# Sixteen and fourteen matrix products of constants per body, in the first and the last layer of a four-layer graph network

## The chip, the core and the metric

The kernel runs on one core of one Trainium2 chip. A core has five engines that run at the same time and wait for each other by semaphores only: TensorE (PE: matrix products, each preceded by a weight load, PEld), VectorE (DVE), ScalarE (ACT), GpSimd (POOL) and SyncE (SP). DMA engines move data between the chip's DRAM and SBUF; GpSimd issues the gathers by index here. PE writes only into PSUM, which has eight banks. The metric is the device time of one execution, in microseconds (us).

## The reference, cut to what matters

Four graph layers run one after the other over 3125 nodes and 103125 edges (50000 random pairs in both directions, and a loop at each node). The first and the last are the ones that the change touches:

```python
def _L0_gnn_ref(entity_emb, edge_emb, q_w, k_w, edge_index, edge_type, ...):   # first layer, 3 hops
    agg = entity_emb
    for _ in range(3):
        h = agg[head]; t = agg[tail]; rel = edge_emb[edge_type]        # 64 kinds of edge
        att = jnp.sum((h @ q_w) * jnp.tanh(rel * t @ k_w), axis=1)
        w = softmax of att over the edges of one head
        agg = segment_sum(w[:, None] * rel * t, head) / count, then normalised to length 1
        out = out + agg + entity_emb

def _L3_gnn_ref(ent_emb, rel_emb, neigh_w, src, dst, rel_id):          # last layer, 474 kinds of edge
    comp = ent_emb[src] + rel_emb[rel_id]
    score = jnp.sum(comp * ent_emb[dst], axis=-1)
    norm = softmax of score over the edges of one dst
    neigh = segment_sum(comp * norm[:, None], dst)
    return jnp.tanh(neigh @ neigh_w)
```

## The kernel before, in words

The edges are first grouped by their node and the nodes are ranked by degree, so that 128 nodes make a block (25 blocks) and every node of a block has nearly the same number of edges. The edges of a block are then handled in **bodies**: a body is 8 slots of 128 edges, one edge per node and slot, cut into two halves of 4 slots (k = 0 and 1). One hop of the first layer has 106 bodies, and there are three hops; the last layer has 116 bodies.

Every engine runs its own loop over the bodies, written out by hand; no scheduler moves anything. What orders the engines among each other is semaphores.

*First layer* (`attention_over_relations`). Per body, GpSimd gathers 8 times 128 rows (L936, `gather_all`), four per half; before each half it waits until the vector engine has used the rows that lay in the same place two bodies ago (`rows_used`, which is also `message_ready`). DVE makes one-hot rows of the edges' kinds (`kinds`, L1717, tile `hot`). PE turns them (`turn_kinds`, L1526, into `hotT_ps`), ACT copies them to SBUF (`move_kinds`, L1585), and PE multiplies them with the table of relations (`relations`, L1537, into `rel_ps`). DVE multiplies a half of the gathered rows with it (`messages`, L1726). PE turns the message (`rights`, L1545), ACT copies it (`move_messages`, L1590), PE multiplies it with `k_w` (L1551), ACT takes the tanh (L1602), DVE scores it (`score`, L1068), ACT takes exponentials and weighs (L1081, L1606), DVE sums (L1734). PE's loop at L1569 takes these in a fixed order: kinds of the body after the next, then for each half the message's turn and product (`rights`) and the relations (`relations`). In the trace's names `left_turned_ps` holds the turned messages and `left_product_ps` their products, since these banks are shared with a projection. DVE's order in a body is: one-hot rows, message half 0, sum, scores, message half 1.

*Last layer* (`composed_attention`). GpSimd gathers in the same way. PE spreads the kinds over the partitions (`widen_kinds`, L2499, into `line_ps`), ACT copies that line (L2546), DVE compares it with the kinds (`hots`, L2611), and PE multiplies the one-hot tiles with the relations in three bf16 parts (`relations`, L2510: 48 products per half, 96 per body, into `rel_ps`). DVE adds the result to the gathered rows (`compose`, L2622), half by half; GpSimd's next gathers wait for that. PE's loop is at L2519.

PE executes its program strictly in order, so a product stands in line behind all that is written ahead of it, whatever it waits for.

Of the kernel before, what the change touches and what calls it, by code (L numbers as in the profile page):

```python
# [5 lines left out]
P = 128  # L6
# [22 lines left out]
class Shapes:  # L29
    def __init__(self, nodes, edges, tiles):  # L30
        self.nodes = nodes
        self.blocks = -(-nodes // P)
        self.rows = self.blocks * P
        self.dummy = self.rows
        self.tiles = tiles
        self.filled = -(-edges // P)
        self.steps = tiles // S
        self.chunks = CHUNKS
        self.stored = 16 * self.blocks
        self.bits = (self.rows - 1).bit_length()  # L40
        self.bodies = tiles * P // S + self.blocks
        assert 2 * self.bodies < 1 << HALF_BITS and self.bodies < 1 << 31 - HALF_BITS


def one_line(eng, begin, end):
# [1378 lines left out]
def attention_over_relations(nc, top, z, c, a, x, h, res, work):  # L1424
# [4 lines left out]
    with ExitStack() as ctx:  # L1429
# [52 lines left out]
        messageT_ps = proj.turned_ps  # L1482
        right_ps = proj.product_ps
        rel_ps = ctx.enter_context(nc.psum_tensor("rel_ps", [P, S, P], F32))

        with nc.Block() as block:

# [30 lines left out]
            def _(pe):  # L1518
# [11 lines left out]
                def relations(m, k):  # L1530


                    pe.wait_ge(hotT_moved, m + 2)
                    for j in range(H // 2):
                        pair = slice(k * H + 2 * j, k * H + 2 * j + 2)
                        for t in range(3):
                            mm = pe.matmul(rel_ps[:, pair, :].rearrange("p s d -> p (s d)"), hotT[:, k * (H // 2) + j, :],  # L1537
                                           parts[:, t, :, :].rearrange("p s d -> p (s d)"), start=(t == 0), stop=(t == 2))
                    mm.then_inc(rel_ready[k], 1)
# [15 lines left out]
                with pe.Fori(0, HOPS) as hop:  # L1555
                    n, m = pe.snap(hop * (all_bodies + 1)), pe.snap(hop * (all_bodies + 2))
                    for k in range(HALVES):

                        pe.wait_ge(right_out[k], n + 1)
                    proj.tensor(pe, hop, lambda b, _: state[:, b + 1, :], lambda _: q_w[:, :], c.ident[:, :],  # L1560
                                lambda many: hop * SLOTS + (many + 1))
                    turn_kinds(m)
                    for k in range(HALVES):
                        relations(m, k)
                    turn_kinds(m + 1)
                    for k in range(HALVES):
                        rights(n, k)
                        relations(m + 1, k)
                    with one_line(pe, 0, all_bodies) as i:  # L1569
                        turn_kinds(m + i + 2)  # L1570
                        for k in range(HALVES):
                            rights(n + i + 1, k)
                            relations(m + i + 2, k)

            @block.scalar
            def _(act):
# [852 lines left out]
def composed_attention(nc, top, z, c, a, x, h, res, work, out):  # L2429
# [6 lines left out]
    with ExitStack() as ctx:  # L2436
# [35 lines left out]
        with ExitStack() as banks, nc.Block() as block:  # L2472
            line_ps = banks.enter_context(nc.psum_tensor("line_ps", [P, S, P], F32))
            rel_ps = banks.enter_context(nc.psum_tensor("rel3_ps", [P, S, D], F32))

            @block.sync
            def _(sp):
# [13 lines left out]
            def _(pe):  # L2491
# [25 lines left out]
                        relations(m, k)  # L2517
                widen_kinds(2)
                with one_line(pe, 0, all_bodies) as i:  # L2519
                    widen_kinds(i + 3)  # L2520
                    for k in range(HALVES):
                        relations(i + 2, k)

# [196 lines left out]
def program(nc, z, a, out):  # L2720
    with ExitStack() as ctx:
# [10 lines left out]
        earlier, zero = sb("earlier", [P, H, P], BF16), sb("zero", [P, D])  # L2732
        ones = sb("ones", [P, P])
        c = Common()
        c.iota_row, c.iota_col, c.iota_rb, c.zero = iota_row, iota_col, iota_rb, zero
        c.ident, c.ident_b = sb("ident", [P, P]), sb("ident_b", [P, P], BF16)
        c.other_deg = sb("other_deg", [P, NB])
        c.natural_deg = sb("natural_deg", [P, 2, NB])
# [131 lines left out]
```

## Time and profile before

| | |
|---|---|
| median of 3 runs | 12366.72 us (12334.18 to 12369.54) |
| the profiled execution | 12370.81 us, its span 12369.0 us |
| busy share of the span | PE 54%, weight loads 42%, DVE 60%, ACT 44%, POOL 50% |
| mean granted TensorE clock | 0.724 of full speed |
| first layer, 2785 to 7540 us of the span | 4755 us |
| last layer, 10690 to 12369 us of the span | 1679 us |

How to read it: busy shares are averages over stages that have different limits, so the two layers are looked at by themselves. The granted clock is 0.5 or 1.0 at any instant (1.2 or 2.4 GHz); a value between is a mean over time. The profile gives a matmul's start, and its end is modelled. In the view by windows the engines stand in the order PE, PEld, DVE, ACT, POOL, each with its busy time and its number of instructions; the granted clock, the DMA share and GB/s follow. A wait is shown behind the instruction that waited, with what released it. A releaser that is called DMA with the name of a tile of another stage (as `logs<-pair_logs`) means only that the semaphore's number had been used there before.

### The profile page before, as it was taken

To read this page: it belongs to the slowest core of one execution; us is meant where nothing else is said; L and a number is where in the kernel's file an instruction comes from. 1 tells how busy PE (TensorE), PEld (TensorE's weight loads), DVE (VectorE), ACT (ScalarE), POOL (GpSimd) and SP (SyncE) were. 2 spreads that over 40 slices of the span, in tenths; PEclk is the share of its full clock that TensorE was granted. 3 is DMA by queue.
4 is the path that set the end of the run, shared out by engine and by line. 5 is a ranking of instruction groups with operands and counts; after the bars stand their busy time and mean duration, and the time that the engine had idled before them with its cause. 6 is when DMAs were issued, how large, how long until landed. Compare 5 with 4: busy or idle time off the path is not lost. (4 is left out here: it accounts for less than half of the span.)

```text
span 12369.0 us, 212741 instructions
## 1 busy us (share of the span) xinstructions
PE 6676.3 (54%) x62098; PEld 5198.2 (42%) x62099; DVE 7367.2 (60%) x20819; ACT 5458.7 (44%) x11558; POOL 6156.9 (50%) x5470
## 2 busy tenths in 40 slices
PE   3222238544454454444444445876777877466665
PEld 2222126433343343333333334554555543455554
DVE  8222288555555545555455556987988961455555
ACT  2000020344554545545454454986887950233333
POOL 1666600215554555555555553874775841555554
PEclk8555555566766677667776667998999998677777
DMA  1000001351111111111111111211111245211111
GB/s 28 21 21 21 12 24 62 116 186 37 37 36 34 37 37 38 35 36 37 36 39 35 36 36 39 59 52 41 50 53 47 55 132 204 37 37 37 37 37 37
DMA packets 409945, 616.13 MB, mean 50 GB/s; under 512 B 266423, under 2 KB 323345, under 8 KB 386089
## 3 DMA queue, kind: packets, MB, share of 16 engines
q0 software_dynamic: 183568, 368.87, 11.7%
q1 hardware_dynamic: 158736, 160.31, 4.0%
q10 hardware_dynamic: 67497, 85.32, 2.0%
q8 instruction: 54, 0.88, 0.0%
q14 instruction: 90, 0.74, 0.0%
HBM read 510.99 MB, written 104.71 MB: 50 GB/s over the span
## 5 line engine op out<-in xcount | busy, mean ns | idle before, releaser
L936 POOL DMA_INDIRECT l_land<-table,l_words x2624 | 2528.7, 964 | 2244.4 <-DVE message L1726 867.8
L1551 PE MATMUL left_product_ps<-k_w,messageT 128*128 128x128 f32 x5136 | 1061.2, 370 | 1944.0 <-ACT messageT L1590 1152.8
L1551 PEld LDWEIGHTS left_product_ps<-k_w,messageT 128*128 128x128 f32 x5136 | 902.3, 264 | 2141.9 <-ACT messageT L1590 1310.2
L1952 POOL DMA_INDIRECT ell<-gat_stage_pay,gat_stage_at x806 | 1566.7, 1944 | 257.9 <-issue 245.3
L2510 PE MATMUL rel_ps<-relation_parts,hot 128*128 128x128 bf16 x11328 | 1026.3, 258 | 679.2 <-issue 666.0
L2510 PEld LDWEIGHTS rel_ps<-relation_parts,hot 128*128 128x128 bf16 x11328 | 896.0, 119 | 794.9 <-issue 781.7
L936 POOL DMA_INDIRECT l_land<-table_l,l_words x848 | 816.1, 962 | 714.9 <-DVE message L1726 432.9
L2047 ACT COPY gat_probT<-gat_ps 128x512 f32<-128x512 f32 (+1 forms) x2100 | 1020.0, 553 | 173.5 <-PE gat_ps L1992 92.1
L252 POOL DMA_INDIRECT ell<-pay,position x806 | 794.9, 986 | 507.9 <-issue 259.2
L1726 DVE TENSOR_TENSOR message<-l_land,rel_ps 128x512 f32<-128x512 f32 x642 | 438.3, 683 | 1002.7 <-PE rel_ps L1537 451.4
L1606 ACT ACTIVATE weighed<-kept,l_prob 128x128 f32 x3120 | 988.0, 390 | 67.8 <-issue 36.2
L1590 ACT COPY messageT<-left_turned_ps 128x512 f32<-128x512 f32 x642 | 375.4, 585 | 1057.9 <-DMA perm<-perm_dram 392.1
L1068 DVE CUSTOM_DVE_ANT_0 product<-right,left_now 128x128 f32<-128x128 f32 x3120 | 701.6, 285 | 136.1 <-issue 116.9
L1537 PE MATMUL rel_ps<-relation_parts,hotT 128*128 128x256 bf16 x3888 | 766.4, 354 | 2.0 <-ACT hotT L1585 1.4
L1998 PE MATMUL gat_ps<-gat_probT,h 128*32 128x128 f32 x15000 | 726.5, 284 | 66.5 <-issue 46.1
L1734 DVE TENSOR_REDUCE part<-weighed 128x128 f32<-128x1024 f32 x393 | 748.4, 1904 | 0.9 <-issue 0.9
L1992 PE MATMUL gat_ps<-ident,gat_logit 128*128 128x128 f32 x3750 | 586.1, 289 | 244.7 <-ACT gat_logit L2039 228.4
L353 ACT CAST coarse<-count (+1 forms) x34 | 40.5, 1192 | 1510.4 <-DVE count L496 1510.4
L1992 PE MATMUL gat_ps<-ident,work 128*128 128x128 f32 x3750 | 581.9, 286 | 181.4 <-ACT work L2039 154.1
L1081 ACT ACTIVATE l_prob<-l_shifted,l_fall 128x9 f32<-128x9 f32 x506 | 153.7, 304 | 1126.3 <-DVE l_fall L1075 1014.9
L289 PE MATMUL match_ps<-loT 128*128 128x128 f16 x1632 | 247.6, 307 | 730.2 <-DVE loT L534 378.7
L1992 PEld LDWEIGHTS gat_ps<-ident,gat_logit 128*128 128x128 f32 x3750 | 414.7, 143 | 412.0 <-ACT gat_logit L2039 258.2
(365 smaller groups left out, 15459.7 us busy)
## 6 DMA issues: line engine op xcount, KB each, us to landing
gcn_edges<-counts SPq DMA_DIRECT2D x50, 1600.0 KB
rows<-low_dram SPq DMA_DIRECT2D x34, 1536.0 KB
l_land<-table,l_words POOLq DMA_INDIRECT x2624
counts<-pair_turned_sb ACTq DMA_DIRECT2D x12, 3200.0 KB
logs<-pair_logs ACTq DMA_DIRECT2D x12, 3200.0 KB, 18.2
l_land<-table_l,l_words POOLq DMA_INDIRECT x848
ell<-pay,position POOLq DMA_INDIRECT x806
ell<-gat_stage_pay,gat_stage_at POOLq DMA_INDIRECT x806
```

Source lines behind the costliest of these rows:

```text
L252: pool.indirect_dma_start(c.ells[0][:, :], bass.IndirectOffsetOnAxis(ap=position[:, 0, t:t + 1], axis=0), pay[:, t, :], None).then_inc(pla ...
L936: pool.indirect_dma_start(self.land[:, p, s, :], None, table[:, :], bass.IndirectOffsetOnAxis(ap=self.words[:, p, s, 0:1], axis=0)).then_i ...
L1068: return self.nc.vector.tensor_tensor_reduce(product, rows, own, op0=ALU.mult, op1=ALU.add, scale=-1.0, scalar=0.0, accum_out=self.fall[:, ...
L1537: mm = pe.matmul(rel_ps[:, pair, :].rearrange("p s d -> p (s d)"), hotT[:, k * (H // 2) + j, :], parts[:, t, :, :].rearrange("p s d -> p ( ...
L1551: mm = pe.matmul(right_ps[:, k * H + j, :], messageT[:, k, j, :], k_w[:, :], start=True, stop=True)
L1606: last = nc.scalar.activation(weighed[:, s, :], kept[:, bass.ds(n % 2, 1), s, :].rearrange("p a d -> p (a d)"), ACT.Copy, scale=soft.prob[ ...
L1734: V.tensor_reduce(part[:, :], weighed[:, :, :].rearrange("p s f -> p f s"), AX.X, ALU.add)
L1952: pool.indirect_dma_start(c.ells[1][:, :], bass.IndirectOffsetOnAxis(ap=stage_at[n % 2][:, t:t + 1], axis=0), stage_pay[n % 2][:, t, :], N ...
L1992: mm = pe.transpose(ps[:, q % 4, r * P:(r + 1) * P], logit[t % 2][:, j * P:(j + 1) * P], c.ident[:, :])
L1998: mm = pe.matmul(ps[C * r:C * (r + 1), 4 + t % 2, 0:P], xs[:, 4 * q + r, t * C:(t + 1) * C], probT[:, q % 4 * 4 + r, :], start=(q == 0), s ...
L2047: nc.scalar.copy(probT[:, q % 4 * 4:q % 4 * 4 + rows_of(q), :].rearrange("p r d -> p (r d)"), ps[:, q % 4, 0:rows_of(q) * P]).then_inc(mov ...
L2510: mm = pe.matmul(rel_ps[:, k * H + s, :], hot[:, k, g, s, :], parts[:, g, t, :], start=(g == 0 and t == 0), stop=(g == PARTS - 1 and t == 2))
```

## The change

PE's loops in the two layers get products of two constant tiles: the bf16 identity times `earlier` (a 128 x 512 bf16 tile of zeros and ones from the start of the program). Each writes a whole PSUM bank, `spare_ps`, that nothing reads, waits for nothing and tells nobody. In the first layer ten stand behind the relations of half 0 and six behind those of half 1. In the last layer seven stand ahead of `widen_kinds` and seven behind it. No other engine's program changes.

```diff
--- before.py
+++ after.py
@@ -40,6 +40,12 @@
         self.bits = (self.rows - 1).bit_length()
         self.bodies = tiles * P // S + self.blocks
         assert 2 * self.bodies < 1 << HALF_BITS and self.bodies < 1 << 31 - HALF_BITS
+
+
+def stay_warm(pe, spare, c, many):
+
+    for _ in range(many):
+        pe.matmul(spare[:, :], c.ident_b[:, :], c.earlier[:, :, :].rearrange("p h e -> p (h e)"), start=True, stop=True)
 
 
 def one_line(eng, begin, end):
@@ -1482,6 +1488,7 @@
         messageT_ps = proj.turned_ps
         right_ps = proj.product_ps
         rel_ps = ctx.enter_context(nc.psum_tensor("rel_ps", [P, S, P], F32))
+        spare_ps = ctx.enter_context(nc.psum_tensor("spare_ps", [P, H * P], F32))
 
         with nc.Block() as block:
 
@@ -1571,6 +1578,7 @@
                         for k in range(HALVES):
                             rights(n + i + 1, k)
                             relations(m + i + 2, k)
+                            stay_warm(pe, spare_ps, c, 6 if k else 10)
 
             @block.scalar
             def _(act):
@@ -2472,6 +2480,7 @@
         with ExitStack() as banks, nc.Block() as block:
             line_ps = banks.enter_context(nc.psum_tensor("line_ps", [P, S, P], F32))
             rel_ps = banks.enter_context(nc.psum_tensor("rel3_ps", [P, S, D], F32))
+            spare_ps = banks.enter_context(nc.psum_tensor("spare3_ps", [P, H * P], F32))
 
             @block.sync
             def _(sp):
@@ -2517,7 +2526,9 @@
                         relations(m, k)
                 widen_kinds(2)
                 with one_line(pe, 0, all_bodies) as i:
+                    stay_warm(pe, spare_ps, c, 7)
                     widen_kinds(i + 3)
+                    stay_warm(pe, spare_ps, c, 7)
                     for k in range(HALVES):
                         relations(i + 2, k)
 
@@ -2732,7 +2743,7 @@
         earlier, zero = sb("earlier", [P, H, P], BF16), sb("zero", [P, D])
         ones = sb("ones", [P, P])
         c = Common()
-        c.iota_row, c.iota_col, c.iota_rb, c.zero = iota_row, iota_col, iota_rb, zero
+        c.iota_row, c.iota_col, c.iota_rb, c.zero, c.earlier = iota_row, iota_col, iota_rb, zero, earlier
         c.ident, c.ident_b = sb("ident", [P, P]), sb("ident_b", [P, P], BF16)
         c.other_deg = sb("other_deg", [P, NB])
         c.natural_deg = sb("natural_deg", [P, 2, NB])
```

In PE's program, the loop of the first layer over the bodies was this (one pass; a row is an instruction, with its output, its inputs and its size):

```order
L1526 MATMUL hotT_ps<-ident_b,hot 128x128 x4
L1543 ISA
L1545 MATMUL left_turned_ps<-ident,message 128x128 x4
L1547 REGISTER_ALU
L1551 MATMUL left_product_ps<-k_w,messageT 128x128 x4
L1533 REGISTER_ALU
L1537 MATMUL rel_ps<-relation_parts,hotT 128x256 x6
L1545 MATMUL left_turned_ps<-ident,message 128x128 x4
L1551 MATMUL left_product_ps<-k_w,messageT 128x128 x4
L1537 MATMUL rel_ps<-relation_parts,hotT 128x256 x6
L1569 REGISTER_ALU
```

and is now this (lines moved by seven, the helper is L48):

```order
L1533 MATMUL hotT_ps<-ident_b,hot 128x128 x4
L1550 ISA
L1552 MATMUL left_turned_ps<-ident,message 128x128 x4
L1554 REGISTER_ALU
L1558 MATMUL left_product_ps<-k_w,messageT 128x128 x4
L1540 REGISTER_ALU
L1544 MATMUL rel_ps<-relation_parts,hotT 128x256 x6
L48 MATMUL spare_ps<-earlier,ident_b 128x512 x10
L1552 MATMUL left_turned_ps<-ident,message 128x128 x4
L1558 MATMUL left_product_ps<-k_w,messageT 128x128 x4
L1544 MATMUL rel_ps<-relation_parts,hotT 128x256 x6
L48 MATMUL spare_ps<-earlier,ident_b 128x512 x6
```

The ten products stand between the relations of half 0 and the turn of half 1's message; the six are the last of a pass, ahead of the next pass's turn of the kinds. In the last layer PE's loop was:

```order
L2519 UNCONDITIONAL_BRANCH
L2519 ISA
L2499 MATMUL line_ps<-ident_b,kind_b 128x128 x8
L2505 REGISTER_ALU
L2510 MATMUL rel_ps<-relation_parts,hot 128x128 x96
L2519 REGISTER_ALU
L2519 COMPARE_AND_BRANCH
```

and is now:

```order
L2528 UNCONDITIONAL_BRANCH
L48 MATMUL spare_ps<-earlier,ident_b 128x512 x7
L2505 REGISTER_ALU
L2508 MATMUL line_ps<-ident_b,kind_b 128x128 x8
L48 MATMUL spare_ps<-earlier,ident_b 128x512 x7
L2514 REGISTER_ALU
L2519 MATMUL rel_ps<-relation_parts,hot 128x128 x96
L2528 REGISTER_ALU
L2528 COMPARE_AND_BRANCH
```

All fourteen stand ahead of the 96 products of relations of their pass, seven of them ahead of `line_ps`.

## Rows read from the trace of the kernel before

**Rows 1.** Page, part 5: group, count | busy us, mean ns | idle before, ended by.

```profile
L936 POOL DMA_INDIRECT l_land<-table,l_words x2624 | 2528.7, 964 | 2244.4 <-DVE message L1726 867.8
```

**Rows 2.** Windows, first layer, graph attention, last layer: stretch, length, busy (count) by engine, PEclk, DMA.

```profile
2785.00:7540.00 4755.00, 2283.44 (x12996) 1856.96 (x12996) 2563.21 (x11383) 2364.44 (x5872) 2488.10 (x2579) 0.69 0.14 36
7540.00:10170.00 2630.00, 1945.51 (x23653) 1385.65 (x23654) 2250.80 (x1448) 2050.77 (x3650) 1723.41 (x906) 0.93 0.20 56
10690.00:12369.00 1679.00, 1007.79 (x11673) 897.08 (x11673) 933.96 (x4160) 547.66 (x1338) 862.75 (x894) 0.74 0.18 37
```

**Rows 3.** Lines, first layer (columns as in group 1).

```profile
L936 POOL DMA_INDIRECT l_land<-table_l,l_words x848 | 816.1, 962 | 714.9 <-DVE message L1726 432.9 <-issue 280.1 <-remote 1.8
...
L1726 DVE TENSOR_TENSOR message<-l_land,rel_ps 128x512 f32<-128x512 f32 x640 | 436.9, 683 | 999.4 <-PE rel_ps L1537 451.4 <-DMA other_deg<-degree_dram,perm 450.2 <-issue 94.2
...
L1585 ACT COPY hotT<-hotT_ps 128x512 bf16<-128x512 bf16 x322 | 187.3, 582 | 624.6 <-DMA logs<-pair_logs 463.5 <-issue 93.2 <-PE hotT_ps L1526 67.8
```

**Rows 4.** Timeline, first layer, one body: start us, length, instructions [idle before, releaser].

```profile
4468.63 0.94 POOL L936 DMA_INDIRECT l_land<-table_l,l_words  x1 [3.29 <-DVE message L1726]
...
4473.88 0.82 PE L1537 MATMUL rel_ps<-relation_parts,hotT 128*128 128x256 bf16 x6
...
4474.54 0.39 PE L1526 MATMUL hotT_ps<-ident_b,hot 128*128 128x128 bf16 x4
...
4477.48 0.97 POOL L936 DMA_INDIRECT l_land<-table_l,l_words  x1 [0.30 <-issue]
...
4480.06 0.59 ACT L1585 COPY hotT<-hotT_ps 128x512 bf16<-128x512 bf16 x1 [4.57 <-DMA logs<-pair_logs]
...
4480.14 0.69 DVE L1726 TENSOR_TENSOR message<-l_land,rel_ps 128x512 f32<-128x512 f32 x1 [0.37 <-issue]
...
4481.19 2.07 PE L1551 MATMUL left_product_ps<-k_w,messageT 128*128 128x128 f32 x8 [5.82 <-ACT messageT L1590]
...
4481.61 0.94 POOL L936 DMA_INDIRECT l_land<-table_l,l_words  x1 [3.17 <-DVE message L1726]
...
4483.05 1.49 PE L1537 MATMUL rel_ps<-relation_parts,hotT 128*128 128x256 bf16 x6
...
4484.33 1.06 PE L1545 MATMUL left_turned_ps<-ident,message 128*128 128x128 f32 x4
...
4484.76 0.69 DVE L1726 TENSOR_TENSOR message<-l_land,rel_ps 128x512 f32<-128x512 f32 x1 [3.11 <-PE rel_ps L1537]
```

**Rows 5.** Timeline, last layer, one body: TensorE and GpSimd.

```profile
11006.73 1.08 POOL L936 DMA_INDIRECT l_land<-table,l_words  x1 [3.58 <-DVE comp L2622]
...
11008.65 0.61 PE L2499 MATMUL line_ps<-ident_b,kind_b 128*128 128x128 bf16 x8
...
11009.09 2.15 PE L2510 MATMUL rel_ps<-relation_parts,hot 128*128 128x128 bf16 x35
...
11012.42 0.22 PE L2510 MATMUL rel_ps<-relation_parts,hot 128*128 128x128 bf16 x1 [1.17 <-issue]
...
11015.70 0.94 POOL L936 DMA_INDIRECT l_land<-table,l_words  x1 [0.30 <-issue]
...
11018.14 4.07 PE L2510 MATMUL rel_ps<-relation_parts,hot 128*128 128x128 bf16 x37 [0.47 <-issue]
...
11020.80 1.08 POOL L936 DMA_INDIRECT l_land<-table,l_words  x1 [4.16 <-DVE comp L2622]
```

**Rows 6.** Windows, the same body of the last layer, and a stretch of the grouping stage.

```profile
11006.73:11011.70 4.97, 4.52 (x65) 4.34 (x63) 2.95 (x10) 1.63 (x3) 3.92 (x4) 0.83 0.14 40
11011.70:11018.12 6.42, 1.50 (x6) 0.47 (x6) 3.62 (x23) 0.93 (x4) 3.86 (x4) 0.77 0.27 47
11018.12:11025.14 7.02, 7.00 (x91) 6.92 (x91) 2.38 (x7) 2.44 (x8) 3.42 (x4) 0.72 0.16 26
557.00:592.00 35.00, 0.86 (x9) 0.62 (x9) 1.65 (x2) 0.00 (x0) 26.38 (x28) 0.50 0.02 1
```

**Rows 7.** Source, L1537 in the first layer: duration ns min/median/max, first and last start.

```profile
L1537 PE MATMUL rel_ps<-relation_parts,hotT x3870: 272/421/421, 2803.3 to 7533.2; 128*128 128x256 bf16 x194
```

## The prediction

> **What bounds the kernel now.** I read the windows by stage first. The reader is to see there that the first layer takes 4755 us with PE busy 48%, DVE 54%, ACT 50%, POOL 52%, at a granted clock of 0.69, and the last layer 1679 us with PE busy 60%, at 0.74; graph attention, where PE has dense work, has 0.93 [rows 2]. No engine is full, so each layer goes round a loop of waits. Next the groups: GpSimd sat idle 714.9 us in one hop of the first layer, 432.9 us of it until a message of DVE, while its 848 gathers took 816.1 us; DVE's messages waited 451.4 us for `rel_ps` of PE, and ACT's copies of `hotT` sat idle 624.6 us, most of it put down to a semaphore's former user [rows 3]. 848 gathers are 106 bodies a hop; the 2624 of the other table less two hops leave 928, 116 bodies in the last layer [rows 1, 3].
>
> Then the timeline of one body, which carries this prediction. In the last layer GpSimd gathers eight times without a break from 11006.73 to 11016.64. PE runs 8 and then 35 products at full pace (35 in 2.15 us, 0.057 us apart), and then stalls without waiting for anybody: six products in 6.42 us. At 11018.14, 1.50 us behind the last gather's end, it goes on with 37 in 4.07 us (0.107 us apart, the lower clock), and the next gathers start at 11020.80 [rows 5, 6]. So during a long run of gathers PE gets its instructions through at about one product a microsecond, after 65 products or so that still pass [rows 6]; on reading along the layer I find this in nearly every body. A stretch of 35 us in the grouping stage shows 28 gathers beside 9 products [rows 6]. In the first layer the same stall shows in completions: the turn of the kinds is over at 4474.93 by its modelled end, and ACT, which waits for it alone, starts at 4480.06, 5.1 us later and 1.6 us behind the last of eight gathers; DVE's message starts 0.08 us after that, and GpSimd's next gathers at 4481.61 [rows 4]. A body of this kind takes 12.98 us (4468.63 to 4481.61), one of the last layer 14.07.
>
> The loop is thus: gathers (10 us), 1.5 us until PE is released, what PE still has to do before DVE can free a half, gathers again. PE's line-up after the release is on the path, and PE's idle time lies mostly in the stall, where it cannot use it. In the last layer PE is busy 7.00 of the 7.02 us after the release [rows 6]: it waits for nothing there.
>
> The Trainium skill (Perfetto Trace Analysis, section on the tensor engine instruction) says that the profiler estimates a matmul's end from its size and does not observe it. By that rule the 5.1 us may be work and not a late message; the order of the loop is the same either way.
>
> **The change part by part.** It removes and moves nothing on other engines; it adds 16 x 318 products in the first layer (3 x 106 bodies) and 14 x 116 in the last.
>
> *Price of a product.* No row has bf16 products of 512 columns. Those of 256 columns: six in 0.82 us, 0.11 us apart at full clock, and six in 1.49, 0.21 apart at half [rows 4]; in both the last one's own length is taken off, 0.27 and 0.42 us, the shortest and the longest of the line [rows 7], and the rest divided by five. Bounds: the same as 256 columns, 0.11, or twice that, 0.22, at full clock, and 0.21 or 0.43 at half. I take twice, as the 128-column products of the last layer are half of the 256-column ones, 0.057 against 0.11 [rows 4, 5].
>
> *The ten, first layer.* They stand behind the relations of half 0 and ahead of the turn of half 1's message. Behind the release PE runs product, relations, turn without a gap: 4481.19, 4483.05, 4484.33 [rows 4]. The turn of half 1 comes 10 x 0.22 = 2.2 us later (4.3 at half clock), then its copy, product and relations, which DVE needs for a later message, and GpSimd for its gathers. I take 2.2 us in full. If GpSimd hid them, the cost would be 0; bounds 0 and 4.3.
>
> *The six, first layer.* 1.3 us (2.6) ahead of the next turn of the kinds. What hides them is DVE's sum and scores, which come before it needs these results, and the stall itself; I take 0. Without the cover: 1.3 to 2.6.
>
> *What a faster clock gives back there.* After the release product, relations and turn run at half clock: 2.07, 1.49 and 1.06 us, 4.62 together. The relations take 0.82 for 1.49 at full clock [rows 4], 0.55 of it; for the three that is 2.08 us less. The clock is at half for 62% of the layer (0.69 is 0.38 full and 0.62 half). The products raise it only where PE can execute, not in the stall, so I take a fifth of 2.08, 0.4 us; bounds 0 and 2.08 x 0.62 = 1.3.
>
> First layer: (2.2 + 0 - 0.4) x 318 = +572 us. Bounds: (0 - 1.3) x 318 = -413 and (4.3 + 2.6) x 318 = +2194.
>
> *The fourteen, last layer.* They stand ahead of the relations. If what passes before the stall is a count (65 products), fourteen products of relations are left over behind the release: 14 x 0.057 to 0.107 = 0.8 to 1.5 us, I take 1.1. The fourteen take 3.1 us, so the stall is shorter by as much and lets some three products fewer pass: 0.3 us. Sum 1.4 x 116 = +162 us. If the stall begins at a time instead (5 us behind the first gather), 3.1 us of front work is lost, and nearly all of half 0's 48 products is left over, some 40 x 0.107 = 4.3 us: +500 us. Below, a full clock for 96 products would give 96 x 0.05 x 0.52 = 2.5 us back: -290 us, or with the 1.4 paid, -128.
>
> Sum against the profiled execution, 12370.8 us, of which 12369.0 is the span: 12370.8 + 572 + 162 = 13105 us. That execution lies 4 us above the median of the runs; I predict 13100.
>
> **The rivals.**
> 1. *The clock pays* (faster). Both layers run at 0.69 and 0.74, a stage with dense work at 0.93 [rows 2]: PE is kept at half clock by gaps, and products in the gaps lift it. For: PE's work behind the release is on the path, and it is at half clock there. Against: the longest gap is the stall, which admits one product a microsecond. With the products hidden and half of the two gains: 12371 - (413 + 290) / 2 = 12020 us. It decides if PE's true idle time falls where the products stand. The Trainium skill (TensorE: Matmul & The Clock Gate, section on why this matters for your kernels) states this as a rule: keep TensorE busy continuously to get and hold the higher clock. The trace agrees on the two levels and on 0.93 in the dense stage.
> 2. *Hidden*. The products fit where PE waits for DVE, and the clock in the loop stays. For: GpSimd's ten microseconds a body are a floor, and PE is idle half of the first layer. Against: rows 6, where it is not idle after the release. 12370 to 12450 us.
> 3. *All in line* (slower by more). The ten and the six are on the path at a clock between, (2.2 + 1.3) x 318 = 1113, and the last layer loses by time, 500: 13980 us. For it: a later half breaks the run of eight gathers in two, each with its own 1.5 us behind it.
> 4. That the change does nothing is excluded by PE's program, where all products stand in the loops.
>
> **How the numbers follow.** Forecast 0.62, its own range 12600 to 13600; rival 1 0.12; rival 2 0.14; rival 3 0.12. The range that should hold 8 in 10 leaves out rival 1, most of rival 2's part near zero and the far end of rival 3: 12400 to 13900. A measurement of this kernel tells about 0.3% (37 us) from no change. Faster: rival 1, 0.12. Same: 0.06 of rival 2. Slower: the rest, 0.82.
>
> **What would show it.** Right: the first layer takes about 5330 us and the last about 1840; the time from a run of gathers' start to the next is longer by 1.5 to 2 us in both; PE's products of constants in the last layer at full pace ahead of the stall, and 20 to 30 products of relations between the release and the next gathers where there are some ten now; DVE's wait for `rel_ps` of PE grows; GpSimd's idle time until a message of DVE grows by about the whole loss. The granted clock rises, to about 0.8 in both, and does not pay. Wrong: the stall behind the gathers is gone or shorter with the higher clock; the ten at a price of 0.11 us; the next gathers start as soon as now behind the release; or a loss in another stage, where nothing was changed.

## The result, and the profile after

The kernel after took 12997.04 us (median of 9 runs, 12977.68 to 13060.69) beside 12383.36 us for the kernel before on the same chip (10 runs): ratio 1.0505, 95% interval 1.0484 to 1.0526. It is slower by some 615 us. The forecast was 13100 us, range 12400 to 13900.

The profiled execution of after has a span of 13034.1 us, 665 us above that of before. Windows from the first to the last message of the first layer, and from the first to the last `comp` of the last layer (columns as in [rows 2]), of before:

```profile
2773.20:7529.30 4756.10, 2286.41 (x13004) 1859.24 (x13004) 2559.96 (x11373) 2361.70 (x5862) 2497.07 (x2588) 0.69 0.14 36
10587.30:12300.00 1712.70, 1047.20 (x12072) 932.54 (x12072) 965.82 (x4336) 566.48 (x1392) 891.32 (x923) 0.74 0.19 37
```

and of after:

```profile
2782.60:8073.50 5290.90, 3237.52 (x18070) 2186.78 (x18071) 2567.22 (x11371) 2352.96 (x5862) 2468.60 (x2588) 0.81 0.13 33
11115.90:12962.20 1846.30, 1351.45 (x13676) 1070.99 (x13677) 965.58 (x4337) 565.47 (x1393) 890.07 (x923) 0.82 0.17 34
```

The first layer is longer by 534.8 us and the last by 133.6, 668 together, which is the whole difference of 665 (3 us of it fall elsewhere). The busy time of DVE, ACT and POOL is as before; only PE has more, and the granted clock went from 0.69 to 0.81 and from 0.74 to 0.82. A higher clock and a longer time stand in the same row. The profiled execution lies 39 us above the median of after, so the layer differences are a little too large for the 615 us of the medians.

The page's groups of after that answer to [rows 1, 3], and the products of constants:

```profile
L942 POOL DMA_INDIRECT l_land<-table,l_words x2624 | 2508.3, 956 | 2760.7 <-DVE message L1734 1280.0
...
L48 PE MATMUL spare_ps<-earlier,ident_b 128*128 128x512 bf16 x6712 | 1766.4, 410 | 0.0
...
L942 POOL DMA_INDIRECT l_land<-table_l,l_words x848 | 806.7, 951 | 888.0 <-DVE message L1734 618.4
...
L1092 DVE CUSTOM_DVE_ANT_0 l_spent<-l_prob,l_mass 128x9 f32<-128x9 f32 x509 | 86.2, 169 | 1364.4 <-ACT weighed L1614 780.8
...
L1734 DVE TENSOR_TENSOR message<-l_land,rel_ps 128x512 f32<-128x512 f32 x642 | 438.4, 683 | 488.7 <-PE rel_ps L1544 271.7
```

GpSimd's idle time grew by 516.3 us ahead of one table's gathers and by 173.1 ahead of the other's, 689 together against 665 of span: the loss is gathers that start later. DVE's wait shows elsewhere than I said: its idle time ahead of `message` fell from 999.4 us to 488.7, and 1364.4 stand ahead of `l_spent`, which waits for ACT's weighing, where before had 528.8.

One body of the last layer, timeline of TensorE and GpSimd:

```profile
11341.59 1.09 POOL L942 DMA_INDIRECT l_land<-table,l_words  x1 [3.40 <-DVE comp L2633]
...
11343.28 2.83 PE L48 MATMUL spare_ps<-earlier,ident_b 128*128 128x512 bf16 x7
...
11346.39 1.67 PE L48 MATMUL spare_ps<-earlier,ident_b 128*128 128x512 bf16 x7
...
11347.90 1.67 PE L2519 MATMUL rel_ps<-relation_parts,hot 128*128 128x128 bf16 x27
...
11350.48 0.94 POOL L942 DMA_INDIRECT l_land<-table,l_words  x1 [0.30 <-issue]
...
11352.99 4.69 PE L2519 MATMUL rel_ps<-relation_parts,hot 128*128 128x128 bf16 x57 [0.51 <-issue]
...
11356.82 1.08 POOL L942 DMA_INDIRECT l_land<-table,l_words  x1 [5.39 <-DVE comp L2633]
```

and the windows of that body: until the stall, the stall, and from the release to the next gathers.

```profile
11341.59:11350.10 8.51, 7.98 (x67) 5.39 (x66) 4.84 (x16) 1.64 (x3) 6.68 (x7) 0.76 0.17 47
11350.10:11352.98 2.88, 0.65 (x3) 0.20 (x3) 1.81 (x19) 0.00 (x0) 1.02 (x2) 0.90 0.16 46
11352.98:11356.82 3.84, 3.83 (x45) 3.84 (x46) 1.47 (x5) 3.37 (x10) 0.00 (x1) 0.63 0.02 2
```

67 products pass ahead of the stall where [rows 6] have 65, but in 8.51 us instead of 4.97, and fourteen of them are products of constants. The stall ends 1.57 us behind the last gather (11351.42). The products that were passed over stand behind it, at 0.63 of the clock. Such numbers are counted in the traces, here and below; a run of gathers goes on as long as less than 1.7 us lie between one gather and the next. Over the layer, in runs of eight gathers, the median number that passes is 65 before and 66 after.

The median time from the run's end to the next gathers is 4.83 us before and 5.35 after, but a median hides the loss here. The mean went from 4.7 to 6.0 us, and the mean number of products between the run's end and the next gathers from 33 to 50. After has two kinds of runs: in 40 of 104 the next gathers come in under 5 us, behind 23 products (median), and in 45 they come after 7 to 10 us, behind 79; before has 1 of 102 of the second kind. One stretch of each kind from the release to the next gathers, in windows of after:

```profile
11418.13:11420.35 2.22, 2.22 (x22) 2.22 (x23) 1.47 (x5) 0.62 (x1) 0.00 (x0) 0.50 1.13 48
11446.14:11452.72 6.58, 6.58 (x73) 6.58 (x74) 3.98 (x27) 2.54 (x7) 0.00 (x0) 0.60 0.03 3
```

### The profile page after: what moved, and what is told of

It is laid out like the page before. It is cut to its first block and busy times, and to the rows that moved or that the text cites. A ratio compares the mean times of both kernels' runs of the same rounds, so it can differ in the third digit from the quotient of the medians.

```text
span 13034.1 us, 226281 instructions
## 1 busy us (share of the span) xinstructions
PE 7931.7 (61%) x68810; PEld 5664.1 (43%) x68811; DVE 7372.7 (57%) x20819; ACT 5448.6 (42%) x11558; POOL 6133.3 (47%) x5470
## 5 line engine op out<-in xcount | busy, mean ns | idle before, releaser
L1558 PE MATMUL left_product_ps<-k_w,messageT 128*128 128x128 f32 x5136 | 946.7, 341 | 1642.6 <-ACT messageT L1598 1467.1
L48 PE MATMUL spare_ps<-earlier,ident_b 128*128 128x512 bf16 x6712 | 1766.4, 410 | 0.0
L1558 PEld LDWEIGHTS left_product_ps<-k_w,messageT 128*128 128x128 f32 x5136 | 800.4, 238 | 1807.6 <-ACT messageT L1598 1590.8
L2519 PE MATMUL rel_ps<-relation_parts,hot 128*128 128x128 bf16 x11328 | 982.3, 256 | 513.8 <-issue 507.2
L48 PEld LDWEIGHTS spare_ps<-earlier,ident_b 128*128 128x128 bf16 x6712 | 708.3, 107 | 751.2 <-issue 226.4
L1092 DVE CUSTOM_DVE_ANT_0 l_spent<-l_prob,l_mass 128x9 f32<-128x9 f32 x509 | 86.2, 169 | 1364.4 <-ACT weighed L1614 780.8
L1734 DVE TENSOR_TENSOR message<-l_land,rel_ps 128x512 f32<-128x512 f32 x642 | 438.4, 683 | 488.7 <-PE rel_ps L1544 271.7
L1544 PE MATMUL rel_ps<-relation_parts,hotT 128*128 128x256 bf16 x3888 | 688.4, 327 | 2.0 <-issue 1.4
```

Of the source, the lines that this page charges most:

```text
L48: pe.matmul(spare[:, :], c.ident_b[:, :], c.earlier[:, :, :].rearrange("p h e -> p (h e)"), start=True, stop=True)
L1558: mm = pe.matmul(right_ps[:, k * H + j, :], messageT[:, k, j, :], k_w[:, :], start=True, stop=True)
L2519: mm = pe.matmul(rel_ps[:, k * H + s, :], hot[:, k, g, s, :], parts[:, g, t, :], start=(g == 0 and t == 0), stop=(g == PARTS - 1 and t == 2))
```

## The experiments

Ratios are to the kernel before on the same chip. They ran on three chips, none of them that of the result; before took 12414.0 us on the first (products in one layer, narrow products, relations first), 12467.7 on the second (half of the gathers, fewer instructions) and 12761.1 on the third. Layer times are from the profiled execution, first to last start of `message` and of `comp`. The only trace of before is from the chip of the result (4756 and 1713 us), so a layer's difference to it crosses chips. The untouched layers of the first two runs tell how much that is: 19 us in the first layer and 4 in the last.

**One layer at a time.** From after, the products of the other layer's loop taken out:

```diff
# last layer's products out
-                    stay_warm(pe, spare_ps, c, 7)
                     widen_kinds(i + 3)
-                    stay_warm(pe, spare_ps, c, 7)
# first layer's products out
-                            stay_warm(pe, spare_ps, c, 6 if k else 10)
```

> The sixteen products of the first layer alone, none in the last. Theory (the ten stand in PE's line behind the release, on the path): the first layer takes as long as in the kernel with all thirty, 5290 us, the last as long as before, 1713; 12383 + 535 = 12920 us. Rival (the two layers disturb each other, by a clock that one's load takes from the other): the last layer differs from 1713 by more than 20 us, and the total by more than that from 12920. Rival that the clock pays: below 12383.

> The fourteen products of the last layer alone, none in the first. Theory (fourteen products of relations more are left over behind the release): the last layer at 1847 us, +134; 12383 + 134 = 12517 us, first layer as before at 4757. Rival (the loss in the last layer is of something that the first layer's products leave behind): 12383, no change.

Measured: first layer only 12937.91 us, ratio 1.0420 (1.0393 to 1.0447), layers 5248 and 1717 us (this profiled execution lies 96 us below the median). Last layer only 12542.36 us, ratio 1.0090 (1.0062 to 1.0118), layers 4775 and 1843. Each layer's loss comes with its own products, and the two add up to 1.051.

**The same count, hardly any columns.**

```diff
-        pe.matmul(spare[:, :], c.ident_b[:, :], c.earlier[:, :, :].rearrange("p h e -> p (h e)"), start=True, stop=True)
+        pe.matmul(spare[:, 0:8], c.ident_b[:, :], c.earlier[:, 0, 0:8], start=True, stop=True)
```

> All thirty products stay, but each is 8 columns wide instead of 512 (its output is 8 columns of the bank that nothing reads). Theory (columns, so PE's time, on the path in the first layer; the count in the last): first layer +0.3 to 0.6 us a body for ten short ones, 100 to 190 us; last layer still about +130 us, since fourteen instructions take fourteen of the some 65 that pass ahead of the stall; 12610 to 12700 us. Rival A (number of instructions counts in both layers, since in the stall each one passes at about 1 us): first layer as with wide ones, 12950 to 13000. Rival B (time counts in both, the stall begins at a time and not at a count): the last layer below +40, 12400 to 12550 in all. The clock should fall back to about 0.70 and 0.74.

Measured 12925.01 us, ratio 1.0391 (1.0357 to 1.0425). Windows over the two layers:

```profile
11050.40:12859.90 1809.50, 1107.99 (x13696) 967.91 (x13696) 965.37 (x4336) 564.12 (x1392) 889.48 (x923) 0.74 0.19 35
2777.10:7970.60 5193.50, 2492.99 (x18067) 2069.87 (x18068) 2562.06 (x11373) 2363.60 (x5862) 2465.76 (x2588) 0.67 0.14 33
```

+437 us in the first layer of the 535 that the wide ones cost, +97 of 134 in the last. By the medians of this one chip: 511 us in all, of the 652 that the wide ones of the two layers cost apart. A narrow product follows the one before it by 0.025 us, a wide one by 0.216 us at full clock and 0.427 at half (starts in the trace), so sixteen narrow ones are 0.4 us of PE a body and cost 1.37. My theory said 100 to 190 us for the first layer and fell there; rival A came nearest, with 12950 to 13000. Most of the cost stays when the columns are nearly gone, in both layers. So most of it goes by instructions and not by PE's time; whether by their number or by their place, this run does not tell.

How it costs in the first layer is seen in two runs of sixteen gathers that begin alike. Before (timeline, PE, ACT and GpSimd; the run is 3538.88 to 3560.03):

```profile
3538.88 0.94 POOL L936 DMA_INDIRECT l_land<-table,l_words  x1 [11.68 <-DVE message L1726]
...
3549.57 0.95 PE L1545 MATMUL left_turned_ps<-ident,message 128*128 128x128 f32 x4
3550.61 0.59 ACT L1585 COPY hotT<-hotT_ps 128x512 bf16<-128x512 bf16 x1 [1.90 <-PE hotT_ps L1526]
...
3554.18 0.59 ACT L1590 COPY messageT<-left_turned_ps 128x512 f32<-128x512 f32 x1 [2.99 <-DMA perm<-perm_dram]
3554.82 2.07 PE L1551 MATMUL left_product_ps<-k_w,messageT 128*128 128x128 f32 x8 [4.29 <-issue]
...
3557.96 1.06 PE L1545 MATMUL left_turned_ps<-ident,message 128*128 128x128 f32 x4
...
3562.19 0.59 ACT L1590 COPY messageT<-left_turned_ps 128x512 f32<-128x512 f32 x1 [5.25 <-DMA pair_x_now<-in_x,perm]
...
3563.79 0.94 POOL L936 DMA_INDIRECT l_land<-table,l_words  x1 [3.75 <-DVE message L1726]
```

With narrow products (the run is 4392.10 to 4412.85):

```profile
4392.10 0.94 POOL L942 DMA_INDIRECT l_land<-table,l_words  x1 [7.67 <-DVE message L1734]
...
4397.43 0.46 PE L48 MATMUL spare_ps<-earlier,ident_b 128*128 128x8 bf16 x10
...
4401.16 0.29 PE L48 MATMUL spare_ps<-earlier,ident_b 128*128 128x8 bf16 x6
4401.32 0.38 PE L1533 MATMUL hotT_ps<-ident_b,hot 128*128 128x128 bf16 x4
4401.54 0.61 PE L1552 MATMUL left_turned_ps<-ident,message 128*128 128x128 f32 x4
...
4415.24 0.58 ACT L1593 COPY hotT<-hotT_ps 128x512 bf16<-128x512 bf16 x1 [13.12 <-DMA logs<-pair_logs]
...
4416.36 2.07 PE L1558 MATMUL left_product_ps<-k_w,messageT 128*128 128x128 f32 x8 [14.22 <-ACT messageT L1598]
...
4421.31 0.94 POOL L942 DMA_INDIRECT l_land<-table,l_words  x1 [8.47 <-DVE message L1734]
```

By the end of the gathers 58 products have started in the first, 40 of them ahead of a pause of 4.3 us, and 56 in the second, of which sixteen are of constants. So before gets one half further (product, relations, turn) while the gathers run; with the products of constants that half is left over, and the next gathers come 8.47 us behind the run instead of 3.75. PE was done early in the second (4402.2), and ACT got the word 13 us later, 2.4 us behind the last gather. The loss is a step: a half is inside the run or behind it. Of the runs of sixteen, 48 of 77 in before have under 5 us behind them and 7 have 7 to 10; with narrow products 0 and 65 of 65. ACT's idle time ahead of the copy of `hotT` went from 624.6 us [rows 3] to 1179, the sum of its releasers.

The rhythm of after, with wide products, is another one, and the two runs do not explain it. It has 15 runs of sixteen (13 with 7 to 10 us behind them), 92 of twelve, 81 of eight and 88 of four; before has 77, 51, 25 and 61. There are 314 runs in all with 1986 us between them, against 253 with 1413: the gathers are broken off more often, and the mean time behind a run is 6.3 us instead of 5.6. What of this comes from the columns and what from the count was not separated.

**Relations ahead of the product.** From before, no products of constants; PE fills its wait for ACT's copy.

```diff
                         for k in range(HALVES):
-                            rights(n + i + 1, k)
+                            turn_message(n + i + 1, k)
                             relations(m + i + 2, k)
+                            products(n + i + 1, k)
```

> From the kernel before, no products of constants: in the first layer PE makes the relations between a message's turn and its product with k_w, so that it has work while ACT copies the turned message, and the relations are there earlier. Theory (what PE does behind the release sets DVE's message and by that the gathers): relations earlier by the product (1.1 us at full clock, 2.07 at half) at each half, of which half or so counts: 0.5 to 1 us a body x 318, 12070 to 12230 us. Rival (hidden, since DVE is late for other reasons): 12340 to 12420. Rival on the other side (the product comes later by the relations' 0.8 to 1.5 us, and with it tanh, score and weights, for which DVE waits): 12500 to 12700.

Measured 12291.57 us, ratio 0.9898 (0.9876 to 0.9920): faster, by 122 us where about 150 to 310 were expected (12070 to 12230 beside 12383). First layer 4668 us. 120 runs of sixteen gathers instead of 77, and 82 of them with under 5 us behind. PE's idle time ahead of `left_product_ps` fell from 1937.3 to 1131.5 us (lines, 2785 to 7500 us of either):

```profile
L1559 PE MATMUL left_product_ps<-k_w,messageT 128*128 128x128 f32 x5128 | 1030.1, 365 | 1131.5 <-ACT messageT L1599 762.9 <-issue 367.7
```

**Half of the gathers.** From before and from after:

```diff
+        self.nc.vector.memset(self.land[:, :, :, :], 1.0)
...
-                for s in range(h * H, (h + 1) * H):
+                for s in range(h * H, h * H + FEW_ROWS):      # FEW_ROWS = 2
                     pool.indirect_dma_start(
```

> From the kernel before: in both layers only two of the four gathers of each half are made, and the rows of the other two are left at 1.0, so the output isn't the reference's. PE's program is untouched. Theory (PE's stall belongs to a long run of gathers and to the number of products that fit into it): a run of a body is 5 us long; stalls of PE are shorter, 1 to 3 us instead of 6, and end 1.5 us behind the last gather as before; the last layer's body falls from 14.7 to 9 to 11 us. Rival (the stall is PE's own, by its loop's return or its wait): PE's stall stays 5 to 6 us a body, and the body falls by less than 2 us.

> As the run before it (two of four gathers of each half, output not the reference's), with the thirty products of constants. Theory (an instruction costs because it must come in during or behind a run of gathers, 0.1 us or so each when released, and up to 1 us within the stall): the products cost less than the 535 and 134 us that they cost beside the full gathers, unless PE is full; the last layer's body is then PE's 104 + 14 instructions, 9 to 11 us at 0.22 us for each of the fourteen. Rival (the products cost their columns and PE is in line): +3.1 us a body in the last, +360 us, and +3.5 us in the first, +1100.

Measured, one run each: 10626.73 and 10959.99 us. One body of the last layer without the products, windows as above:

```profile
9661.92:9666.15 4.23, 3.78 (x56) 3.66 (x54) 3.30 (x10) 3.27 (x8) 3.28 (x4) 0.84 0.14 33
9666.15:9667.62 1.47, 0.43 (x2) 0.10 (x1) 1.10 (x4) 0.00 (x0) 0.64 (x1) 1.00 0.29 72
9667.62:9671.50 3.88, 3.73 (x64) 3.58 (x64) 3.54 (x25) 1.53 (x6) 0.00 (x1) 1.00 0.05 8
```

The stall is 1.47 us instead of 6.42 and ends 0.85 us behind the last of the four gathers (9666.79), and the median body is 8.6 us, a little less than the 9 to 11 expected. The stall belongs to the run of gathers; nothing in PE's program was changed. Whether it belongs to GpSimd's issuing or to the traffic that follows is not separated: the last packet of the gathers' DMA queue ends 1.2 us behind the last gather (median of the last layer, before), about when PE is released. With the products the last layer is 1170 us instead of 1128 (+43, at a granted clock of 0.99 instead of 0.90), the first 3878 instead of 3554 (+324). So with short runs the products are cheaper in both layers, and still do not gain. Each is one execution.

**Fewer instructions in the last layer.** From before; one f32 product instead of three bf16 parts:

```diff
-                            for t in range(3):
-                                mm = pe.matmul(rel_ps[:, k * H + s, :], hot[:, k, g, s, :], parts[:, g, t, :],
-                                               start=(g == 0 and t == 0), stop=(g == PARTS - 1 and t == 2))
+                            mm = pe.matmul(rel_ps[:, k * H + s, :], hot[:, k, g, s, :], relation[:, g, :],
+                                           start=(g == 0), stop=(g == PARTS - 1))
```

> From the kernel before: in the last layer PE takes the relations in one f32 product for each slot and group of kinds instead of three bf16 ones, so 32 products a body instead of 96, with the one-hot tiles in f32. The time of PE stays about as it is: an f32 product of 128 columns took 0.26 us at half clock in the timeline of the kernel before, three bf16 ones 0.32. Theory (the number of PE's instructions in a run of gathers counts; some 62 to 65 pass ahead of the stall in four kernels): 40 a body pass without a stall, the body falls from 14.7 by 2 to 2.5 us, 230 to 290 us, 12090 to 12150 beside 12383. Rival A (PE's time counts): within 40 us of before. Rival B (slower: DVE's eight f32 one-hot rows take up to twice 0.36 us, 2.9 us a body more, on the path): up to +330, 12700.

Measured 12381.85 us, ratio 0.9915 (0.9895 to 0.9934): -106 us by the ratio, -86 by the medians, half or less of what I gave. Window and one run of twelve gathers:

```profile
10721.50:12351.70 1630.20, 1138.43 (x8360) 1089.27 (x8360) 1077.21 (x4337) 552.13 (x1393) 951.21 (x923) 0.82 0.21 38
```

```profile
10974.36 1.23 POOL L936 DMA_INDIRECT l_land<-table,l_words  x1 [2.51 <-DVE comp L2613]
10975.22 7.41 PE L2508 MATMUL rel_ps<-relation,hot 128*128 128x128 f32 x64 [1.04 <-DVE hot L2602]
...
10982.47 0.61 PE L2498 MATMUL line_ps<-ident_b,kind_b 128*128 128x128 bf16 x8
...
10984.83 1.38 PE L2508 MATMUL rel_ps<-relation,hot 128*128 128x128 f32 x10 [1.75 <-DVE hot L2602]
10986.94 0.27 PE L2508 MATMUL rel_ps<-relation,hot 128*128 128x128 f32 x1 [0.73 <-issue]
```

Each f32 product with this weight is two in the trace, so the body has 72, not the 40 that I reckoned, against 104. PE is busy longer (1138 us against 1047) and the layer is shorter by 82 us; a price by PE's time would have made it longer. (The next run, on the same chip with this layer untouched, has 1731 us, so the gain there is some 100.) DVE's one-hot rows are in f32 here too, so it is not the instructions alone that changed. 82 products pass here ahead of the stall, in 12.6 us; the median in stalled runs of twelve is 75. The number is thus not fixed: it is 62 to 66, by medians, in five kernels whose stall begins 4.5 to 6.3 us into a run of eight, and grows a little in longer ones.

**The same in the first layer.**

```diff
-                        for t in range(3):
-                            mm = pe.matmul(... hotT[...], parts[:, t, :, :] ..., start=(t == 0), stop=(t == 2))
+                        mm = pe.matmul(... hotT[...], parts[:, :, :] ..., start=True, stop=True)
```

> From the kernel before: in the first layer the relations of a half are two f32 products of 256 columns instead of six bf16 ones, 24 products a body instead of 32, at about the same time of PE. Theory (number of instructions): two bodies, a run of sixteen gathers, need 48 instead of 64 products, so the stall of the second body goes; the idle time between runs of gathers, 1477 us in all, falls by 200 to 400 us: 12000 to 12180. It also says what one product less is worth: the narrow ones cost 437 us for 16 x 318, 0.086 us each, so 8 x 318 fewer save at least 219 us. Rival (PE's time): two f32 products of 256 columns at 0.4 to 0.5 us each against six of 0.21 to 0.11: within 60 us of before. Slower if f32 copies by ACT take longer on the path: +0.1 to 0.3 us x 318, up to +95.

Measured 12481.83 us, ratio 1.0000 (0.9984 to 1.0017): no gain, a miss of the count's theory, by which 200 to 400 us should have gone. A half has four instructions for six, not two, and they take longer, 891.7 us in the three hops (window 2785 to 7500) against 754.5:

```profile
L1534 PE MATMUL rel_ps<-relation_parts,hotT 128*128 128x256 f32 x2521 | 891.7, 491 | 1.4 <-issue 1.4
```

Four instructions fewer a body and 0.4 us more of PE behind the release at half clock, at each half, fit a sum near zero, but this run changed two things at once and does not prove it.

**Where the products stand in the first layer.** From after, without the last layer's: the ten alone, the six alone, and from before three between each message's turn and the wait for its copy.

```diff
# ten alone
+                            if not k:
+                                stay_warm(pe, spare_ps, c, 10)
# six alone
+                            if k:
+                                stay_warm(pe, spare_ps, c, 6)
# three at each half, instead of both
                     mm.then_inc(messageT_ready[k], 1)
+                    stay_warm(pe, spare_ps, c, 3)
                     pe.wait_ge(messageT_moved[k], n + 1)
```

> In the first layer only the ten products behind the relations of half 0, none of the six, and none in the last layer. My prediction's split (the ten on the path, the six hidden): the first layer at 5250 to 5290 us, as with all sixteen; ratio to before 1.042. Rival, the count (each instruction the same, 10 of 16 of the loss of the sixteen alone, about 510 us): +320 us, ratio 1.026.

> In the first layer only the six products behind the relations of half 1, none of the ten, and none in the last layer. My prediction's split: no loss, within 30 us of before, or a gain of up to 100 by the clock. Rival, the count: 6 of 16 of about 510 us, +190 us, ratio 1.015.

> In the first layer three products of constants at each half, six a body, between the turn of the message and its product with k_w, where PE waits for ACT's copy of the turned message in any case (about 0.6 us); none in the last layer. Theory of PE's time: three at 0.216 us fit the wait at full clock, so 0 to +60 us, and the clock may pay, down to -100. Theory of the count (each instruction costs about 0.09 us a body wherever it stands): 6 x 0.086 x 318 = +164 us, ratio 1.013.

Measured, all on the third chip: ten 12798.36 us, ratio 1.0040 (1.0023 to 1.0057); six 12901.25, 1.0123 (1.0093 to 1.0153); three at each half 12758.50, 1.0001 (0.9985 to 1.0018). By the medians the six cost 140 us and the ten 37, the reverse of my split. A price for each instruction fails as well: it gave 320 us for the ten, 190 for the six and 164 for the three at each half, which cost nothing. What an instruction costs in the first layer goes by its place. The place shows in ACT's idle time ahead of `hotT`, for the six and for the ten (lines, 2800 to 8000 us):

```profile
L1594 ACT COPY hotT<-hotT_ps 128x512 bf16<-128x512 bf16 x321 | 186.6, 581 | 1697.7 <-DMA logs<-pair_logs 1502.7 <-issue 117.0 <-PE hotT_ps L1533 78.0
```

```profile
L1594 ACT COPY hotT<-hotT_ps 128x512 bf16<-128x512 bf16 x324 | 188.0, 580 | 650.6 <-DMA logs<-pair_logs 623.8 <-issue 20.0 <-PE hotT_ps L1533 6.8
```

The six stand just ahead of the turn of the kinds, and with them alone it is cut off by the stall: 66 of 68 runs of sixteen have 7 to 10 us behind them. The number of products that get through is not fixed. Take the runs of sixteen in whose last 4 us PE starts nothing. In most of them PE had started 40 products since the run's first gather in before (18 of 24), 45 with the six (65 of 67), 48 with three at each half (60 of 68) and 56 with narrow ones (all 65); with f32 relations it is 36 (22 of 42). The place is the same each time: behind the turn of half 0's message, where PE next has to wait for ACT's copy. The other 53 of the 77 runs of before get past this place in time.

The ten break these long runs up instead (one of sixteen is left, 153 of eight), with 5.2 us behind the median run of eight.

These ratios can't be added to those of the first chip. Before is slower by 347 us on the third chip. What comes ahead of the first layer took some 30 us more there in all kernels, and the last layer some 30, so nearly 290 us lie by subtraction in its first layer (an estimate: some 5030 to 5080 us, by the chip it is compared with). The three-at-each-half kernel, as fast as before there, has 62 of 70 runs of sixteen with 7 to 10 us behind them. That before itself runs in the longer rhythm on that chip is the likely reading; no trace of it there was taken, so it is not shown, nor is what in the chip makes it. If it is so, the prices of the ten, the six and the three are prices beside a kernel that is cut off already, and are likely larger on the first chip.

**Both gains.** The relations ahead of the product and the f32 relations of the last layer together, both diffs as above.

> The two edits that made the kernel before faster, together and without products of constants: in the first layer the relations between the message's turn and its product (ratio 0.9898), in the last layer the relations in f32 with fewer instructions (ratio 0.9915). Theory (two layers, two separate gains): 0.9898 x 0.9915 = 0.9814, 12150 us beside 12383. Rival (one of the two was the chip's spread): 0.985 to 0.992.

Measured 12343.44 us beside 12761.11, ratio 0.9676 (0.9652 to 0.9699): the largest gain, by more than the two gave apart (0.9814), its first layer 4763 us. Part of it may be before's slowness on this chip. 58 of 80 runs of sixteen have under 5 us behind them and none has 7 to 10.

## Why the prediction was right, point by point

The last layer came out by the mechanism that was forecast. The first layer, four fifths of the loss, came out near its sum by luck, and the total with it: the split that made the sum was wrong.

- *The loop* (gathers, 1.5 us to the release, PE's rest, gathers): right. GpSimd's idle time took the whole loss, and with half of the gathers the stall went from 6.42 to 1.47 us.
- *Price of a product*, 0.22 us at full clock and 0.43 at half: right, 0.216 and 0.427. But it was not what decided: 8 columns instead of 512 took off only 98 of 535 us and 37 of 134. The Trainium skill (TensorE: Matmul & The Clock Gate, section on the back-to-back issue gap) gives a formula for the gap of an isolated stream, which makes 216 ns at full clock and 427 at half for 512 columns, as measured. For a stream of weight loads and products the same section gives about 131 ns for 512 columns; here each product has its weight load and the gap is 216, and the measurement decides.
- *Ten on the path, six hidden* (+2.2, 0): the sum, 1.8 us a body or +572, lies near the +535 measured (1.68), and that is luck. The step itself failed. The six alone cost 140 us and the ten alone 37, and sixteen narrow ones, 0.4 us of PE, cost 1.37 us. In its place the runs show a step: the stall cuts PE off at the turn of half 0's message, and what is then left, a whole half, stands behind the release. With the six, and with sixteen narrow ones, nearly every run of sixteen is cut off there, in before 24 of 77. What decides whether a run is cut off stays open; it is not a fixed count, since 36 to 56 products pass.
- *The clock gives back 0.4 us*: the clock rose to 0.81 as foreseen. Its worth wasn't measured alone; wide products, with a clock of 0.81, are slower than narrow ones at 0.67, so it does not pay for its columns.
- *The last layer by count*, +162 us: +134 measured. Mechanism right: 65 and 66 products pass, and the stall begins later (4.5 and 6.3 us, medians), as a count demands and a time forbids. The number left over was right too, 17 more on the mean for the 14 foreseen, and so was its price, 1.25 us a run of eight for 1.4. What I had not foreseen is that it comes in steps, 23 products in one run and 79 in another. The 20 to 30 that I announced between release and next gathers, for some ten now, were wrong on both sides: the mean is 33 before and 50 after, and the body of [rows 5] itself has 26, the part of its 37 that starts ahead of 11020.80.
- *DVE's wait for `rel_ps` grows*: wrong, 451.4 fell to 271.7 us. DVE now waited sooner, for ACT's weighing (425.2 us before, 780.8 after).
- *Rivals.* The clock pays: excluded by after, and most plainly by half gathers, where the clock is 0.99 and the layer is longer. Hidden: excluded for the thirty together; three at each half, on the third chip, were hidden. All in line, 13980: it had the loss per product and its place wrong.

## What to carry to other kernels

Where an engine stalls beside long runs of gathers, its instructions cost more by where the stall cuts the program than by their columns. Put what other engines wait for ahead of the cut, and keep out of that stretch what can stand elsewhere. The better order brought 1.0% here and fewer instructions in the last layer 0.85%, together 3.2% on another chip; fewer instructions in the first layer brought nothing, so a count alone does not foretell a gain. A higher clock brought nothing either. Before filling a gap to lift the clock, ask whether the engine could execute anything in that gap. One narrow run (same count, hardly any work) tells instructions from time, and a run for each place tells place from count. Where bodies come in two kinds, read means and the spread, since a median hides the step.

## What was not expected of the hardware

- During a run of gathers by GpSimd, PE gets some 62 to 66 products through (last layer), then one per 0.7 to 1.4 us, until 0.85 to 1.6 us behind the last gather. A finished group's word to ACT can come as late: 13 us in the narrow run above, by PE's modelled end.
- What limits the number was not found. The Trainium skill (Runtime: NRT & Kernel Launch, section on instruction fetch mechanics) says that an engine's instructions are fetched ahead over a DMA queue of its own, that this is hidden by the pace of issue, and that a taken branch may force a fetch. Starved fetching would look like this stall, and then it is not hidden here; but no run separated it from delayed semaphores. In the narrow run PE's records were done at 4402.2 and ACT started at 4415.24, which looks like a late word, and in the last layer PE starts one product in 0.7 to 1.4 us, which looks like late instructions. The cause stays open.
- An f32 product with an f32 weight (not a turn by `ident`) appears as two instructions, each with its weight load.
- The same kernel's first layer can differ by nearly 290 us between chips, by subtraction, while the rest differs by some 60.
